# A graph network kernel: its first stage written out without a loop, and five orders inside a step changed

### Which function is being tuned?

```python
def rgcn_layer(x, src, dst, edge_type, W, root, bias):     # root [256, 256], W [16, 64, 4, 4]
    xj = x[src]
    out0 = x @ root + bias
    def body(out, inputs):
        r, Wr = inputs
        mask = (edge_type == r).astype(x.dtype)
        s = jax.ops.segment_sum(xj * mask[:, None], dst, num_segments=N)
        cnt = jax.ops.segment_sum(mask, dst, num_segments=N)
        h = s / jnp.maximum(cnt, 1.0)[:, None]
        hb = h.reshape(N, NUM_BLOCKS, d // NUM_BLOCKS)
        return out + jnp.einsum('nbi,bio->nbo', hb, Wr).reshape(N, d), None
    out, _ = jax.lax.scan(body, out0, (jnp.arange(R), W))
    return out
h = relu(rgcn_layer(x, src, dst, edge_type, W1, root1, bias1))
h = rgcn_layer(h, src, dst, edge_type, W2, root2, bias2)
return _layernorm(x + h, axis=-1)
```

### Which lines change?

The loop of the first stage is written out, so that every one of its steps is straight code. In each step, the transpose of the first half of group g+3 moves ahead of the chunk's weights on TensorE, and VectorE takes its low part at the end of the step that made it, not in the next. ScalarE's bias copy for the first half of layer two of g+1 moves ahead of the second relu. VectorE makes the chunk's suffix matrix ahead of its products. The 15 later type pieces go from steps 0 to 14 to steps 2, 12, 22, ..., 142. The second stage keeps its loop.

```diff
+TYPE_STEPS = [10 * k - 8 for k in range(1, TYPE_PIECES)]
 ...
# SyncE, step
-                if g.i is None and 0 < g.at and g.at + 1 < TYPE_PIECES:
-                    type_load(g.at + 1)
+                if g.at - 1 in TYPE_STEPS[:-1]:
+                    type_load(TYPE_STEPS.index(g.at - 1) + 2)
# ScalarE, step
                 if not past(g1):
+                    seed_z(g1, 0, size(g1))
                     relu(g1, 1, size(g1))
-                    seed_z(g1, 0, size(g1))
# VectorE, step
                 if not past(g2):
-                    low_x(g2, 0, size(g2))
                     low_x(g2, 1, size(g2))
                 if more:
                     low_h(g1, 0, size(g1))
                 add_x(g, 1, size(g))
+                for n in ns:
+                    suffix_matrix(ea, n)
                 for n in ns[0:1]:
                     chunk_messages(n)
                 if more:
                     low_h(g1, 1, size(g1))
-                if len(ns) > 1:
-                    suffix_matrix(ea, ns[0])
-                    chunk_messages(ns[1])
+                for n in ns[1:2]:
+                    chunk_messages(n)
                 statistics(g, 1, size(g))
-                if g.i is None and g.at + 1 < TYPE_PIECES:
-                    mark_types(g.at + 1)
+                if g.at in TYPE_STEPS:
+                    mark_types(TYPE_STEPS.index(g.at) + 1)
                 before_moments(g)
                 moments(g, size(g))
-                for n in ns[-1:]:
-                    suffix_matrix(ea, n)
+                if not past(g3):
+                    low_x(g3, 0, size(g3))
 ...
             tables()
+            low_x(Idx(2), 0)
             phase_a(step)(dve)
# TensorE
             def chunk_weights(n):
-                if n.i is None and n.at < A_PRO:
-                    pe.wait_ge(onehot_ready, (n.at + 1) * P // TROW + 1)
+                if n.at > 0 and pieces_of(n.at) > pieces_of(n.at - 1):
+                    pe.wait_ge(onehot_ready, pieces_of(n.at))
                 slot_weights(ea, 0, n)
 ...
                 if not past(g1):
                     layer1(g1, 0, size(g1))
+                if not past(g3):
+                    transpose_x(g3, 0, size(g3))
                 for n in ns[0:1]:
                     chunk_weights(n)
 ...
                 if not past(g3):
-                    transpose_x(g3, 0, size(g3))
                     transpose_x(g3, 1, size(g3))
 ...
+def pieces_of(n):
+
+    return -(-(n + 1) * P // TROW)
# phase_a
-        for k in range(A_PRO):
-            chunks(Idx(k), Idx(k))
-        with eng.Fori(0, A_IT) as i:
-            for v in range(A_UN):
-                chunks(Idx(A_PRO + v, i), Idx(A_PRO + v, i))
-        for k in range(A_END, SINGLE):
+        for k in range(SINGLE):
             chunks(Idx(k), Idx(k))
```

More of the change, by code:

```diff
@@ L47 @@
 SINGLE = NCH - 2 * PAIRED
[L48 to L51, removed]
 P_PRO = 16
@@ L60 @@
 TROW = SLOTS // TYPE_PIECES
+TYPE_STEPS = [10 * k - 8 for k in range(1, TYPE_PIECES)]
 SUM_BANKS = (1, 4, 5, 6)
-assert P_PRO + 8 * P_IT == NCH and A_END + 7 < NG and A_END <= SINGLE and SINGLE + PAIRED + ALONE == NG + 1
-assert TROW * TYPE_PIECES == SLOTS and TYPE_PIECES <= A_PRO
+assert P_PRO + 8 * P_IT == NCH and SINGLE + PAIRED + ALONE == NG + 1
+assert TROW * TYPE_PIECES == SLOTS
 A_LEAD = 3
@@ L71, with __init__ @@
 class Idx:
-    def __init__(self, at, i=None, by=A_UN):
+    def __init__(self, at, i=None, by=8):
         self.at, self.i, self.by = at, i, by
@@ L1019, in step @@
             def step(g, ns, late):
-                before, g1, g2 = g.plus(-1), g.plus(1), g.plus(2)
+                before, g1, g2, g3 = g.plus(-1), g.plus(1), g.plus(2), g.plus(3)
                 more = not past(g1)
@@ L1341, in past @@
     return g.i is None and g.at > NG
-def past_chunks(n):
-    return n.i is None and n.at >= NCH
+def pieces_of(n):
+    return -(-(n + 1) * P // TROW)
 def phase_a(step):
```

### Where does the old version spend its time?

One profiled execution on the slowest core, in us unless ns is written; L12 is line 12 of the kernel. 1 busy time (PEld: TensorE's weight loads), 2 busy tenths in 40 slices (PEclk: granted clock), 3 DMA queues, 4 the chain that ended last, 5 costly groups with the idle time before them and its releaser, 6 DMA issues.

```text
span 2536.9 us, 53572 instructions
## 1 busy us (share of the span) xinstructions
PE 2372.5 (94%) x13864; PEld 1975.4 (78%) x13864; DVE 2289.2 (90%) x5593; ACT 1888.8 (74%) x4364; POOL 1572.4 (62%) x1614
## 2 busy tenths in 40 slices
PE   1699999999998999999999999989999999999998
PEld 1477877877876788888878788768888888888886
DVE  6799989988987889989989999979999999999997
ACT  0488988988987889889889889856656565666565
POOL 0456656656654566566566566547777777777775
PEclk8899999999999999999999999999999999999999
DMA  6487655655778756556556556545555555555442
GB/s 123 104 250 214 195 171 183 194 175 179 190 162 152 173 175 197 173 175 198 174 173 198 175 181 197 189 141 153 153 153 150 151 151 150 147 147 144 138 127 61
DMA packets 229850, 420.65 MB, mean 166 GB/s; under 512 B 48642, under 2 KB 153346, under 8 KB 229448
## 3 DMA queue, kind: packets, MB, share of 16 engines
q1 hardware_dynamic: 177656, 323.30, 43.6%
q0 software_dynamic: 51200, 94.10, 13.0%
q10 hardware_dynamic: 864, 2.01, 0.6%
HBM read 248.54 MB, written 181.85 MB: 170 GB/s over the span
## 4 chain that ended last, share of the span: by engine, by line
PE 72%; issue 11%; POOL 7%; DVE 5%; DMA 2%; ACT 2%; SPq 0%; ACTq 0%; DVEq 0%; POOLq 0%
PE psum L1168 16%; PE psum L1154 15%; PE psum L1294 14%; PE psum L1327 7%; PE psum L1180 5%; PE psum L1137 4%; PE psum L1318 3%; POOL slot_ix L521 3%; PE psum L1191 2%; POOL work L521 2%; PE psum L1308 2%; PE psum L1281 2%; PE psum L1283 2%; POOL work L575 1%; DMA xg<-in_x 1%
## 5 line engine op out<-in xcount | busy, mean ns | idle before, releaser
L1168 PE MATMUL psum<-root_hi,ht_lo 128*128 128x256 f32 x1568 | 494.4, 315 | 57.4 <-ACT psum L653 57.2
L565 POOL TENSOR_TENSOR work<-work 128x512 f32<-128x512 f32 x200 | 207.5, 1037 | 481.3 <-DVE work L1005 481.3
L1005 DVE SCALAR_TENSOR_TENSOR work<-work,psum 128x1024 f32<-128x1024 f32 x400 | 485.7, 1214 | 11.6 <-issue 11.0
L1168 PE MATMUL psum<-root_hi,ht_hi 128*128 128x256 f32 x1568 | 441.1, 281 | 0.0
L1168 PE MATMUL psum<-root_lo,ht_hi 128*128 128x256 f32 x1568 | 440.9, 281 | 0.0
L673 ACT ACTIVATE zg<-zg,nb_d,rs_d 128x256 f32<-128x256 f32 (+1 forms) x784 | 425.9, 592 | 1.1 <-DVE nb_d L872 1.0
L1168 PEld LDWEIGHTS psum<-root_hi,ht_lo 128*128 128x128 f32 x1568 | 297.9, 190 | 134.7 <-ACT psum L653 63.2
L1294 PE MATMUL psum<-root_sb,work 128*128 128x256 f32 x1600 | 380.5, 381 | 3.8 <-ACT work L766 3.8
L841 DVE TENSOR_TENSOR zg<-psum,xg 128x512 f32<-128x512 f32 x392 | 267.5, 682 | 80.3 <-issue 52.5
L1154 PE MATMUL psum<-xt_hi,root_lo 128*128 128x512 f32 (+1 forms) x784 | 316.7, 404 | 18.2 <-DVE xt_lo L832 14.7
L1294 PEld LDWEIGHTS psum<-root_sb,work 128*128 128x128 f32 x1600 | 289.7, 191 | 35.3 <-ACT work L766 4.0
(11 more groups left out here) (115 smaller groups left out, 5551.7 us busy)
## 6 DMA issues: line engine op xcount, KB each, us to landing
xg<-in_x SPq DMA_DIRECT2D x195, 512.0 KB, 4.2
out_y<-zg SPq DMA_DIRECT2D x195, 512.0 KB
src_rows<-work SPq DMA_DIRECT2D x200, 128.0 KB
agg<-work SPq DMA_DIRECT2D x200, 128.0 KB
work<-src_rows SPq DMA_DIRECT2D x200, 128.0 KB, 2.1
work<-agg SPq DMA_DIRECT2D x200, 128.0 KB, 2.1
trow<-typ_slots SPq DMA_DIRECT2D x16, 600.0 KB, 5.8
work<-in_x,src_sb POOLq DMA_INDIRECT x200
```

The costliest lines, as they stand in the source:

```text
L565: nc.gpsimd.tensor_tensor(four[:, :, 0:2], four[:, :, 0:2], four[:, :, 2:4], ALU.add).then_inc(ea.half, 1)
L1005: nc.vector.scalar_tensor_tensor(out_ap, four, scalar, w_ap, op, ALU.mult).then_inc(e.prod, 1)
L1168: last = nc.tensor.matmul(psum[0:m, ZB, a * D:(a + 1) * D], part[:, b, j, t * m:(t + 1) * m], root[:, j, :], start=False, stop=(a == 1 and ...
```

### How long did it take before?

| | |
|---|---|
| time, median of 3 | 2528.82 us (2526.06 to 2531.33) |
| the profiled execution's own time | 2539.07 us |
| its span | 2536.9 us |
| TensorE matmuls (PE) busy | 2372.5 us, 94% |
| VectorE (DVE) busy | 2289.2 us, 90% |
| ScalarE (ACT) busy | 1888.8 us, 74% |
| GpSimd (POOL) busy | 1572.4 us, 62% |
| chain that ended last | PE 72%, issue 11%, POOL 7%, DVE 5%, DMA 2%, ACT 2% |

### Faster or slower?

The edit cost 4.1% of the run time.

The changed kernel took 2631.24 us (median of 4, 2626.03 to 2636.96), the kernel before 2528.91 us beside it: a ratio of 1.0406, with a 95% interval of 1.0381 to 1.0430. It is 102 us slower where 74 us faster was forecast. The profiled execution took 2631.46 us, its span is 2629.6 us.

What follows compares the result with a forecast made beforehand. The prediction took TensorE and VectorE as both nearly full in the first stage, at 7.52 us a step. It summed 2528.8 - 54 - 16 - 4 = 2455 us, with 2430 to 2488 in 8 of 10 cases.

Steps and rivals of the forecast that it cites:

- code fetch: First stage: four engines' long straight code can't be fetched fast enough beside data transfers, giving 2575 us; slower had chance 0.06.
- the transpose only moves work: First stage: the moved transpose, like the suffix matrix, costs nothing if the order suits; no term in the sum.
- Removing the loop: First stage: 13 back edges and an exit go, at 3.5 to 4.5 us each, worth 49 to 63 us, taken as 54.
- The pauses of 3.3 to 3.5 us: At the first-stage loop's back edge every engine stands still this long with nothing to wait for but issue.
- the 5.9 us that counting matmuls in one window had given: Stretch around a back edge: 122 matmuls in place of 160, 25 x 38 / 160 = 5.9 us, part perhaps lost records.
- the 4 us that I took: Cost of each first-stage back edge or exit, put at 3.5 to 4.5 us within the 54 us term.
- lost records: Stretch around a back edge: part of the 5.9 us of missing matmuls was perhaps only missing from the profile.
- 16 + 4 = 20 us: First stage: bias copy ahead of the relu 16 us, half its 32 us bound; spread type pieces 4; suffix matrix nothing.
- where I had put 4: Type pieces: one a step lost about 12 us over 15 steps; spread over 142 steps, 4 us comes back.
- VectorE didn't stop it: First stage: VectorE's floor, 7.34 us of the 7.52 us step, lets through at most 0.18 us a step.

### Why was the prediction wrong?

**The cause.** The change moves one of the two transposes of the group three ahead to before the chunk's weights and layer two's second half. With only that transpose and its low part put back, the changed kernel took 2429.5 us in place of 2631 us; with only that move made in the kernel before, that kernel took 2669.5 us in place of 2536.8 us. The transpose is the whole loss: it costs 202 us here (133 us in the kernel before) and hides a gain of about 107 us of the rest. Most of its cost is the load that it now waits for: with a fifth input buffer and the transpose still early, the kernel took 2465.7 us.

**How it costs.** The timeline of the changed kernel, one turn of the ring (start, duration, instruction, idle time before it):

```profile
264.55 0.34 SPq L334 DMA_DIRECT2D xg<-in_x  x1
...
269.41 0.66 PE L1135 MATMUL psum<-ident_sb,xg 128*128 128x128 f32 x4 [0.36 <-DMA xg<-in_x]
...
271.94 0.69 DVE L838 TENSOR_TENSOR zg<-psum,xg 128x512 f32<-128x512 f32 x1 [1.03 <-PE psum L1166]
...
272.69 0.43 SPq L334 DMA_DIRECT2D xg<-in_x  x1
...
277.42 0.66 PE L1135 MATMUL psum<-ident_sb,xg 128*128 128x128 f32 x4 [0.26 <-DMA xg<-in_x]
```

The load is issued at 264.55, and the transpose that needs it starts 4.86 us later, after a wait. Then come the chunk's weights and layer two, 2.53 us until VectorE's add starts; the add frees the input buffer, and 0.75 us after its start the next load is issued, at 272.69. That is 8.14 us round, and every engine is held to it: TensorE waits for the load, VectorE 1.03 us for layer two, ScalarE for VectorE, GpSimd for the products. The fifth buffer, which gives the load a step more of lead and leaves the order of compute alone, cut TensorE's waits for the load from 113.0 to 4.0 us; this shows that it is the load's time on the ring, and not code fetch or the bias copy. The remaining 36 us to the kernel with the transpose put back go with a step of 7.53 in place of 7.33 us.

The ring has a second way round. What SyncE waited for before its store (L328) and its load (L334), 200 to 1480 us of the changed kernel:

```profile
SPq L328 <- ACT zg L670: 762.3, 149, 6.1
...
SPq L334 <- DVE zg L838: 91.0, 74, 7.3
```

Only 74 of the 149 loads waited for the add. Most others went out right behind the output store that stands ahead of them in SyncE's list and waits for ScalarE's normalised rows: at 272.31 the store, at 272.69 the load, just when the add ended too (272.63). By the order of the lists those rows also stand behind the early transpose, one step back, so the load's time is on the ring either way. A load issued ahead of the store wasn't tried.

For the load's 4.86 us, the Trainium skill, "DMA: Bandwidth & Descriptors", section "Anatomy of one DMA", gives a fit for transfers issued from GpSimd: 2.0 us plus bytes over 436 GB/s, by which 524,288 bytes would take an estimated 3.2 us. This load is issued by SyncE and shares the engines with stores and gathers at a DMA share of 0.6; its median to landing was 4.2 us in the kernel before, longer than the estimate, and the measurement decides.

From 600 to 950 us, where the kernel with the transpose put back kept the DMA engines busier than elsewhere (a share of 0.79, against 0.64 between 1100 and 1400 us), the ring got worse. The windows of the changed kernel and then the one with the transpose put back:

```profile
600.00:950.00 350.00, 300.13 (x1765) 254.96 (x1764) 262.15 (x705) 257.09 (x551) 181.51 (x191) 0.94 0.59 160
```

```profile
600.00:950.00 350.00, 339.05 (x2196) 289.18 (x2195) 326.25 (x875) 316.26 (x687) 224.44 (x236) 1.00 0.79 198
```

By 48 matmuls a step that is 9.52 against 7.65 us. There the load's median to landing was 5.9 us in the kernel with the transpose put back (5.0 us over 200 to 1480 us), and its step grew from 7.33 only to 7.65 us; on the ring the lateness cost far more. Part of it is TensorE's clock, which averages 0.94 there. It fell behind the long waits, as here, where the transposes had waited 1.94 us for the load until 605.5:

```profile
604.00:606.00 2.00, 0.46 (x4) 0.46 (x5) 1.47 (x4) 2.00 (x6) 1.65 (x2) 1.00 0.84 316
606.00:610.00 4.00, 4.00 (x19) 3.64 (x18) 0.68 (x2) 0.83 (x2) 0.97 (x1) 0.57 0.33 131
```

It stood at 1.00 in stretches where the step was already 8.3 us, so it follows from the waits. Over the whole execution the mean granted clock was 0.983 in 2629.6 us against 0.990 in 2426.7 us with the transpose put back, 45 against 24 us below full speed: an estimate of some 20 of the 202 us.

**Which step failed.** The prediction said that the transpose only moves work and costs nothing if the order suits, and gave its place in the sum no term. It should have held the new place against the load. The numbers were in the page and the timeline of the kernel before:

```profile
xg<-in_x SPq DMA_DIRECT2D x195, 512.0 KB, 4.2
...
261.58 0.35 SPq L337 DMA_DIRECT2D xg<-in_x  x1
...
265.21 0.61 PE L1180 MATMUL psum<-wcat,onehot 96*128 96x512 bf16 x2
...
268.63 1.01 PEld L1137 LDWEIGHTS psum<-ident_sb,xg 128*128 128x128 f32 x8
```

From the load's issue to the transposes there were 268.63 - 261.58 = 7.05 us, against 4.2 us to land. The change puts one transpose ahead of the chunk's weights, which start at 265.21, so 3.63 us after the issue: less than the 4.2 us that the load needs. And the issue waits for the add behind layer two, which now stands behind the transpose, so the shortage doesn't pass but comes back: over the 149 groups between 200 and 1480 us, TensorE's weight loads for the transposes waited 105 times for the data, 159.7 us in all. The named way to the slow side, code fetch, was the wrong one; the run with only the loop written out showed no pause.

**What was right, and its size.** Removing the loop was put at 54 us and measured 71 us (2464.5 against 2536.8 us, ratio 0.9722). The pauses of 3.3 to 3.5 us were the right object, but a back edge cost 71 / 13 = 5.5 us in all, nearer to the 5.9 us that counting matmuls in one window had given than to the 4 us that I took. What I left out is TensorE's clock. The kernel before around one back edge, where TensorE stood still until 519.7:

```profile
516.00:519.00 3.00, 0.65 (x3) 0.12 (x2) 0.75 (x2) 0.02 (x1) 1.66 (x2) 1.00 0.46 152
...
520.00:523.00 3.00, 3.00 (x14) 2.90 (x14) 2.03 (x4) 2.35 (x6) 0.00 (x0) 0.51 0.00 0
523.00:526.00 3.00, 3.00 (x21) 2.56 (x20) 2.59 (x5) 1.75 (x4) 1.29 (x2) 1.00 0.89 299
```

Behind the pause the granted clock was at half, the lower of its two levels, for some 3 us (14 matmuls, then 21 in as long). Over the whole execution the mean granted clock was 0.977 in 2536.9 us, and 0.987 in 2462.5 us with the loop written out: 58 against 32 us below full speed, an estimate of 26 us or 2.0 us a back edge. With the pause of 3.4 us that is 5.4 of the 5.5 us. The granted clock of 0.87 in the window around a back edge had shown it; I had put part of the missing matmuls down to lost records. The Trainium skill, "Runtime: NRT & Kernel Launch", section "Instruction fetch mechanics", says that sequential code is streamed mostly hidden while a taken branch to a target outside the two loaded pages stalls the engine. The traces fit both, though none shows which pages were loaded: 3.33 us of issue before VectorE's first instruction after a back edge, and steps of 7.52 us with the loop written out, as undisturbed ones were inside it.

The bias copy ahead of the relu, the suffix matrix and the spread type pieces were put at 16 + 4 = 20 us together and brought 35 us (2464.5 without them, 2429.5 with them, both with the transpose in its old place and the loop written out). How they divide wasn't run, but windows show a part of it. From 110 to 235 us, where the type pieces stood one a step, the kernel with only the loop written out and then the one with all three as well:

```profile
110.00:235.00 125.00, 117.29 (x721) 94.95 (x720) 123.65 (x302) 105.35 (x228) 76.14 (x78) 1.00 0.83 242
```

```profile
110.00:235.00 125.00, 124.40 (x812) 107.56 (x813) 120.97 (x325) 117.27 (x255) 82.11 (x87) 1.00 0.66 202
```

91 matmuls more are 1.9 steps or 14 us; in the 125 us behind that the lead grows by 17 matmuls only (816 against 799), some 3 us. So an estimate of 11 us comes from spreading the pieces, where I had put 4; the later steps that hold a piece may pay some of it back. The rest goes with a shorter step, 7.33 against 7.52 us between 1100 and 1400 us. These 0.19 us aren't reached in every step, since 180 such steps alone would be 34 us. The weight loads' wait for the bias copy went from 32.8 to 6.4 us. VectorE didn't stop it because its own work shrank:

```profile
1100.00:1400.00 300.00, 299.93 (x1965) 259.79 (x1964) 288.58 (x779) 281.69 (x614) 199.43 (x211) 1.00 0.64 199
```

That is 288.58 x 48 / 1965 = 7.05 us of VectorE a step, against 290.27 x 48 / 1916 = 7.27 us with only the loop written out; its suffix matrix took 0.34 us in the new place and 0.62 us in the old.

### What carries over to other kernels?

Before an operation that reads loaded data is moved earlier, subtract the issue time of its load from the new start and compare that with the load's time to landing; if it is less, look whether the load's issue waits, through a buffer that must come free, on something behind the moved operation. If it does, load time, compute and release form a ring whose sum is the new step; here one buffer more opened it. Look also at what stands ahead of the load in the issuing engine's list. When a bundle of small changes is forecast, each move needs its own term, for one of them can outweigh the rest: here -71, -35 and about +200 us. And a pause of TensorE is to be priced with what its clock does behind it.

### What did the runs show of the hardware that was not expected?

The same 128x128 scalar_tensor_tensor on VectorE took 0.62 us (median of 38) as the last of the step, behind the moments, and 0.34 us (median of 37) between the add and the products; with the loop written out but the old place kept it took 0.63 us, so the loop's register operands don't make the difference and the place is the likeliest of what does. In the kernel before with only the transpose moved, where the low part of the transpose stands right behind it, it took 0.48 us (median of 35). Why is open. The granted clock fell to half for some 3 us behind a pause of 3.5 us. And the chain that ended last gave GpSimd and issue 63% of the changed kernel, but 60% of the one with the transpose put back too, which is 202 us faster: its shares didn't point to the cost, while the windows and the list of waits named the pair of load and transpose.
